# fc2 of three batches by seven products in seven sweeps, with one ring of weight tiles

## The diff under test

The first batch keeps its form. For the three others fc1 runs alone, two pairs at a time in four banks (hA, j0, hF, j1), and the whole gelu output h of a batch stays in SBUF (8 pairs x 4 blocks). Then fc2 runs as the same seven products, now over blocks of two output chunks, a half of h and a half of the tokens: one sweep over the 8 pairs for each product, two banks a sweep. Between the sweeps GpSimd forms the differences of h's blocks in place, and VectorE moves or adds the banks into x1T. The sums of weights that the products need (five blocks) are formed by GpSimd, split, and put into DRAM for each batch (`exs`). Both phases take 256 KB weight tiles from one ring of seven. The sums of x move from VectorE to GpSimd.

```diff
+H_OF = {P1: H11, P5: H12, P6: H12, P3: H22, P7: H11, P2: H21, P4: H12}
+RING = 7
+TILES = 2 * BLOCKS * PAIRS
...
-        w2s = nc.dram_tensor("w2s", (HC, P, 2, SHARED), f32, kind="Internal").ap()
-        exs = nc.dram_tensor("exs", (NB + 1, HC, P, 2, PART), f32, kind="Internal").ap()
+        w2k = nc.dram_tensor("w2k", (HC, P, 2, W), f32, kind="Internal").ap()
+        w2r = nc.dram_tensor("w2r", (HC, P, 2, W), f32, kind="Internal").ap()
+        exs = nc.dram_tensor("exs", (NB, NEX, PAIRS, P, 2, PART), f32, kind="Internal").ap()
...
+            def load_tile(b, i):
+
+                slot = i % RING
+                before = (b, i - RING) if i >= RING else (b - 1, TILES + i - RING)
+                if before[0] == 0:
+                    sp.wait_ge(fc1_done, products(0, PAIRS - 1, P4))
+                elif before[1] < 56:
+                    sp.wait_ge(fc1_done, 56 * b + before[1] + 1)
+                else:
+                    sp.wait_ge(fc2_done, fc2s(before[0], before[1] - 56, 1))
+                to = w1c[:, slot, :, :].bitcast(f32)
+                if i < 56:
+                    q, j, e = i // 14, i % 14 // 2, i % 2
+                    sp.dma_start(to, w1s[2 * q + e][:, W_OF[j], :, :]).then_inc(w_in[slot], 16)
+                    return
+                s, p = (i - 56) // PAIRS, i % PAIRS
+                if W_OF[s] in (A11, A12):
+                    sp.dma_start(to, w2k[2 * p + (W_OF[s] == A12)]).then_inc(w_in[slot], 16)
+                else:
+                    sp.dma_start(to, exs[0:b + 1:b, EX_BLOCK[W_OF[s]], p].rearrange("j p i n -> p j (i n)")
+                                 ).then_inc(w_in[slot], 16)
...
+                nc.gpsimd.tensor_tensor(h[:, p, to, :], h[:, p, a, :], h[:, p, c, :], ALU.subtract).then_inc(tsum, 1)
...
+            def unit(b, s, p):
+
+                n = 56 + s * PAIRS + p
+                slot = n % RING
+                hi_, lo_ = hs_tile(s * PAIRS + p)
+                pe.wait_ge(w_in[slot], 16 * ((b - 1) * (TILES // RING) + n // RING + 1))
+                pe.wait_ge(hslo, splits_of_h(b, s * PAIRS + p))
+                tile = w1c[:, slot, :, :].rearrange("p i n -> p (i n)")
+                for o in range(2):
...
+                    three(bank[:, :], wh, wl, hi_, lo_, p == 0 and s in FRESH, p == PAIRS - 1, s not in FRESH
+                          ).then_inc(fc2_done, 1)
...
+            for b in range(1, NB):
+                for s in range(QUADS * BLOCKS):
+                    q, i = s // BLOCKS, s % BLOCKS
+                    product_later(b, 2 * q, i)
+                    product_later(b, 2 * q + 1, i)
+                    for task in SLOT.get(s, []):
+                        job(b, "p", task)
+                for s in range(SWEEPS):
+                    for p in range(PAIRS):
+                        unit(b, s, p)
+                        for task in SW_PE.get((s, p), []):
+                            job(b, "u", task)
...
+                        if i in (P1, P5, P6):
+                            snap_later(b, p, i)
+                        else:
+                            gelu_later(b, p, {P3: 0, P7: 1, P2: 2, P4: 3}[i])
...
+                for s in range(SWEEPS):
+                    for p in range(PAIRS):
+                        split_unit(b, s, p)
+                        if p == EVAC_AT and s > 0:
+                            evacuate(b, s - 1, 0)
+                            evacuate(b, s - 1, 1)
+                        for task in SW_SIDE.get((s, p), []):
+                            task_part(b, "u", task)
...
+                        if b + 1 < NB and (s, p) in SW_XC:
+                            split_x(b + 1, SW_XC[s, p])
```

More of the change, by code:

```diff
@@ L151 @@
[L151 to L173, removed]
@@ L176, in at, with job_table, add @@
[L176 to L189, removed]
+def job_table():
+    table, turns, made = {}, [0] * 8, 0
+    def add(key, bank):
+        nonlocal made
+        made += 1
+        table[key] = (made, bank, turns[bank])
+        turns[bank] += 1
+    n = 0
+    for u in range(U_STEPS):
+        for task in FIRST_U.get(u, []):
+            if task[0] in BANK:
+                add((0, "u", task), 5 + 2 * (n % 2))
+                n += 1
+    first = [turns[5], turns[7]]
+    n = 0
+    for b in range(1, NB):
+        for s in range(QUADS * BLOCKS):
+            for task in SLOT.get(s, []):
+                if task[0] in BANK:
+                    add((b, "p", task), n % 4)
+                    n += 1
+        for s in range(SWEEPS):
+            for p in range(PAIRS):
+                for task in SW_PE.get((s, p), []):
+                    add((b, "u", task), n % 4)
+                    n += 1
+    for task, bank in zip([t for t in TAIL_ORDER if t[0] in BANK], TAIL_BANKS):
+        add((NB, "p", task), bank)
+    return table, first
@@ new lines, with w2_turn, hs_before, products @@
+JOBS, FIRST_TURNS = job_table()
+def w2_turn(n):
+    return n // W2R + 1 - HC // W2R
+def hs_before(n):
+    return {0: -2, 1: -1, 2: -3}[n] if n < HSR else n - HSR
+def products(b, p, i):
+    return p * 7 + i + 1 if b == 0 else 56 * b + (p // 2) * 14 + 2 * i + p % 2 + 1
+def thirds(b, p, k):
+    return 3 * p - 2 + k if b == 0 else 21 + (b - 1) * 24 + (p // 2) * 6 + 2 * k + p % 2 + 1
+def gelus(b, p, k):
+    return 4 * p + k + 1 if b == 0 else 32 * b + (p // 2) * 8 + 2 * k + p % 2 + 1
+def splits_of_h(b, n):
+    return n + 1 if b == 0 else 32 + (b - 1) * 56 + n + 1
@@ L192, in build, with sums_of_h, chunks, ex_set @@
+def sums_of_h(b, kind, p):
+    return (b - 1) * 32 + (kind - 1) * 8 + p + 1
+def chunks(j, k):
+    return PAIRS * j + k + 1
+def ex_set(j, k):
+    if j == 0:
+        return EX_SIDE if k == 7 else EX_HEAD
+    return k % 2
+def ex_use(j, k):
+    if j == 0:
+        return 1 if k == 7 else k + 1
+    return (j - 1) * 4 + k // 2 + 1
 def build(nc, x, tok_e, tok_t, fc1_w, fc2_w, exp_w, exp_b, W1, biases, out):
@@ L353, in wait, with job_no, bank_of, read_of @@
         def wait(eng, s, value):
-            if not (isinstance(value, int) and value <= 0):
+            if value > 0:
                 eng.wait_ge(s, value)
-        def wait_used(eng, kind, b, pos):
-            eng.wait_ge(bank_read[bank_of(kind, pos)], bank_turn(kind, b, pos) + 1)
-        def gate(eng, s, value):
-            wait(eng, s, value)
-            eng.sem_inc(passed, 1)
[L367 to L371, removed]
-            part("tail", NB)
-        def half_of(place, b):
-            return (0, b * 2) if place == "u" else (1, b * 2 + (-1))
-        def products(b, p, i):
-            return b * (PAIRS * 7) + (p * 7 + i + 1)
-        def steps(b, p, per, more):
-            return b * (PAIRS * per) + (p * per + more)
-        def stage(b, p, more):
-            return b * (PAIRS * 3) + (p * 3 + more - 3)
-        def sums_of_x(b, i):
-            return b * 8 + (i + 1)
-        def units(b, n, per=1, more=0):
-            return b * (UNITS * per) + (n * per + more)
-        def splits_of_x(b, i):
-            return b * NX + (i + 1)
-        def x_ready(kind, x_, k):
-            return HEAD_SPLITS.index((x_, k)) if kind == "first" else k * BLOCKS + X_SPLITS.index(x_)
-        def batch_of(ap, b):
-            return ap[bass.ds(b, 1)]
+        def job_no(b, place, task):
+            return JOBS[b, place, task][0]
+        def bank_of(b, place, task):
+            return jb[JOBS[b, place, task][1]]
+        def read_of(b, place, task):
+            return bank_read[JOBS[b, place, task][1]]
+        def wait_used(eng, b, place, task):
+            eng.wait_ge(read_of(b, place, task), JOBS[b, place, task][2] + 1)
+        def half_of(place, b):
+            return (0, 2 * b) if place == "u" else (1, 2 * b - 1)
+        def set_a(b, q):
+            return main[(b + q) % 2]
+        def set_f(b, q):
+            return main[(b + q + 1) % 2]
+        def one_of(ap, b):
+            return ap[bass.ds(b, 1)]
+        def hs_tile(n):
+            j = n % 4
+            if n < HS_MOVES * PAIRS:
+                return xch[:, HS_BLOCKS[j // 2], j % 2, :], xcl[:, HS_BLOCKS[j // 2], j % 2, :]
+            return hr[:, 2 * j, H22, :], hr[:, 2 * j + 1, H22, :]
         block = ctx.enter_context(nc.Block())
@@ new lines, in put_ex, with put_row @@
+            def put_ex(j, k):
+                at = ex_set(j, k)
+                sp.wait_ge(exlo, chunks(j, k) if j else chunks(0, FIRST_EX_ORDER.index(k)))
+                sp.dma_start(exs[j, :, k].rearrange("e p i n -> p e (i n)"),
+                             exo[at][:, :, :, :].rearrange("p e i n -> p e (i n)").bitcast(f32)).then_inc(ex_out[at], 16)
+            def put_row(b, c):
+                if b == NB and c in SHARED_ROWS:
+                    sp.wait_ge(shared_row, SHARED_ROWS.index(c) + 1)
+                elif b == NB:
+                    wait_used(sp, b, "p", ("pool", c))
+                else:
+                    sp.wait_ge(row_sum, (b - 1) * CH + c + 1)
+                rows = last_rows[:, c, :] if b == NB else xnhf[:, c, :]
```

(213 more changed lines are left out.)

1147 lines of the change are left out of this document (593 added, 554 removed).

## What the kernel has to compute

```python
def _L0_cond_ref(x, indices, fc1_w, fc1_b, fc2_w, fc2_b, experts_w, experts_b):
    h = jax.nn.gelu(jnp.einsum('bnd,hd->bnh', x, fc1_w) + fc1_b, approximate=False)
    shared = jnp.einsum('bnh,sh->bns', h, fc2_w) + fc2_b
    We = experts_w[indices]
    be = experts_b[indices]
    expert_x = jnp.einsum('bnh,bph->bnp', h, We) + be[:, None, :]
    return jnp.concatenate([shared, expert_x], axis=-1)
...
x = x + _L0_cond_ref(...)
x = x + _L1_cond_ref(...)   # tanh(x W1 + b1) v, masked softmax over 1024 tokens, pooled x / count
```

## Baseline

| what | before |
|---|---|
| median of 3 runs | 772.4 us (771.07 to 772.84) |
| span of the profiled execution | 769.8 us |
| TensorE busy | 760.3 us, 99%, 3474 matmuls |
| VectorE busy | 397.2 us, 52%, 691 instructions |
| ScalarE busy | 390.0 us, 51%, 678 instructions |
| GpSimd busy | 135.1 us, 18%, 200 instructions |
| DMA | 176.94 MB, mean 230 GB/s, 130716 packets |

### Its profile

How to read it: one execution, slowest core, us unless ns; L and a number is a source line. 1 busy time by engine, 2 the same in 40 slices (tenths; PEclk the granted TensorE clock), 3 DMA queues, 4 the chain that set the end, 5 groups by cost and what they waited for, 6 DMA issues and landing times.

```text
span 769.8 us, 11532 instructions
## 1 busy us (share of the span) xinstructions
PE 760.3 (99%) x3474; PEld 622.6 (81%) x3474; DVE 397.2 (52%) x691; ACT 390.0 (51%) x678; POOL 135.1 (18%) x200
## 2 busy tenths in 40 slices
PE   8999999999999999999999999999999999999996
PEld 6788888888888888888888888888888888888875
DVE  6955667572445332755445433285355533336766
ACT  6856665553546523554446632445354663244645
POOL 3273230400011121320001022050000202205002
PEclk9999999999999999999999999999999999999999
DMA  6899898877874558868786466886787556688642
GB/s 219 288 345 328 306 343 270 280 231 223 247 215 151 178 191 273 272 196 253 216 231 208 148 193 216 275 265 185 234 263 215 177 166 223 208 286 239 192 136 110
DMA packets 130716, 176.94 MB, mean 230 GB/s; under 512 B 10064, under 2 KB 97632, under 8 KB 130656
## 3 DMA queue, kind: packets, MB, share of 16 engines
q1 hardware_dynamic: 130496, 176.20, 72.7%
q0 software_dynamic: 160, 0.01, 0.0%
HBM read 136.33 MB, written 39.85 MB: 229 GB/s over the span
## 4 chain that ended last, share of the span: by engine, by line
PE 93%; issue 2%; ACT 1%; DVE 1%; DMA 1%; SPq 1%; POOL 0%; POOLq 0%; ACTq 0%
PE y L803 15%; PE y L805 15%; PE y L804 15%; PE hA L803 7%; PE hA L805 7%; PE hA L804 7%; PE hF L803 6%; PE hF L805 5%; PE hF L804 5%; PE j L910 2%; DMA xrb<-in_x 1%; PE j L875 1%; PE j L872 1%; PE j L873 1%; PE j L966 1%
## 5 line engine op out<-in xcount | busy, mean ns | idle before, releaser
L803 PE MATMUL y<-hs,w2c 128*128 128x512 f32 x512 | 200.5, 392 | 0.0
L805 PE MATMUL y<-hs,w2c 128*128 128x512 f32 x512 | 199.4, 389 | 0.0
L804 PE MATMUL y<-hs,w2c 128*128 128x512 f32 x512 | 199.3, 389 | 0.0
L803 PEld LDWEIGHTS y<-hs,w2c 128*128 128x128 f32 x512 | 96.1, 188 | 20.6 <-issue 1.0
L805 PEld LDWEIGHTS y<-hs,w2c 128*128 128x128 f32 x512 | 96.1, 188 | 20.1
L804 PEld LDWEIGHTS y<-hs,w2c 128*128 128x128 f32 x512 | 96.2, 188 | 19.7
L803 PE MATMUL hA<-xch,w1c 128*128 128x512 f32 x252 | 99.7, 395 | 1.5 <-DVE xcl L1377 0.7
L805 PE MATMUL hA<-xch,w1c 128*128 128x512 f32 x252 | 98.5, 391 | 0.0
L804 PE MATMUL hA<-xcl,w1c 128*128 128x512 f32 x252 | 98.4, 391 | 0.0
L1094 ACT ACTIVATE hst<-hst,bcol 128x512 f32<-128x512 f32 x62 | 43.9, 721 | 85.2 <-DVE hst L1583 85.2
L1377 DVE TENSOR_TENSOR hs<-gb,hs 128x512 fp32r<-128x512 f32 x64 | 43.9, 717 | 62.4 <-ACT hs L1040 62.4
(11 more groups left out here) (298 smaller groups left out, 1110.0 us busy)
## 6 DMA issues: line engine op xcount, KB each, us to landing
w2c<-w2s SPq DMA_DIRECT2D x114, 384.0 KB, 3.6
w1c<-w1s SPq DMA_DIRECT2D x24, 768.0 KB, 4.4
w2c<-exs SPq DMA_DIRECT2D x114, 128.0 KB, 4.1
w1c<-w1s SPq DMA_DIRECT2D x48, 256.0 KB, 3.5
w1c<-w1s SPq DMA_DIRECT2D x24, 512.0 KB, 4.1
x1T<-in_x SPq DMA_DIRECT2D x32, 256.0 KB, 5.8
w1s<-w1c SPq DMA_DIRECT2D x8, 768.0 KB, 4.5
w2s<-w2c SPq DMA_DIRECT2D x16, 384.0 KB, 4.4
```

The lines of the kernel that those rows point to most:

```text
L803: nc.tensor.matmul(ps, ah, bh, start=first, stop=False, skip_group_check=onto)
L804: nc.tensor.matmul(ps, ah, bl, start=False, stop=False, skip_group_check=onto)
L805: return nc.tensor.matmul(ps, al, bh, start=False, stop=last, skip_group_check=onto)
```

## A guess before measuring

It took TensorE to bound the kernel, 50.00 of 50.00 us busy where the change acts. 772 - 32 = 740 us, +7 for turns, +3 for late tiles and bunches, -1.5 for the tail: 748 us, between 738 and 761.

## Measured

Change in run time: +12.8%.

The changed kernel takes 870.65 us (median of 4 runs, 867.84 to 872.21) against 771.87 us, a ratio of 1.128 (95% interval 1.125 to 1.130). That is 99 us more, where 24 us less were forecast. The work that was to go did go: TensorE starts 3330 matmuls where it started 3474, exactly 144 fewer.

The account below looks back on a forecast made before the run.

Parts of the forecast that it names:

- all late tiles and bunched work: Whole kernel: late weight tiles, with DMA already 0.95 busy in the first fc1, and bunched VectorE work add 3 us.
- 144 matmuls saved at 0.225 us, 32 us: fc2 of three batches: 48 fewer matmuls a batch, all on the path, take 772 us to 740 us.
- The turn from fc1 to the sweeps, 2.3 us three times: At each turn, gelu and both halves of the first split run in a row before TensorE continues: +7 us.
- VectorE has 64 us of work in 76 us of a batch's sweeps: Sweeps: about 92 VectorE instructions at 0.70 us fit in 56 units of 1.35 us, enough but bunched.
- The first fc1, with the expert's weights added, costs part of 3 us: First fc1: five expert weight blocks are also written and read where DMA was 0.95 busy; within the 3 us allowance.
- The tail gives back 1 to 2 us: End of kernel: half of the last x1 is ready early, giving back 1 to 2 us.
- the ring of weight tiles refilled late, 40 us: Seven-tile ring delayed by puts in its queue: 336 waits of 0.12 us, about 788 us; slower overall 0.07.

## Review

### Why the prediction was wrong

It forecast 748 us by a sum of terms; the kernel took 870.65 us, 99 us more than the kernel before. Two causes make most of it. In the first batch, ScalarE and with it TensorE waited for pieces of the expert's weights that stood too late in the queues; with these pieces only moved earlier the kernel took 46.9 us less. In the sweeps, VectorE's splits slowed from 0.69 us to up to 1.8 us beside GpSimd's differences of h; with those differences cut to 32 of 512 columns the kernel took 44.8 us less. The forecast had put all late tiles and bunched work together at 3 us. Term by term:

**144 matmuls saved at 0.225 us, 32 us: right.** The count fell from 3474 to 3330. Where nothing holds TensorE its matmuls still start 0.226 us apart, and in a kernel with GpSimd's differences of h cut to 32 columns it was busy for all of the 81.2 us of the last batch's sweeps.

**The turn from fc1 to the sweeps, 2.3 us three times: right.** TensorE stood for 2.2 us at each of the three turns, while gelu, ScalarE's and VectorE's halves of the first split ran one after the other. After the third turn its clock also fell for seven matmuls, about 1.4 us more, which the term did not have.

**VectorE has 64 us of work in 76 us of a batch's sweeps: wrong, the first of the two main causes.** The step multiplied 92 instructions by 0.70 us, the duration with GpSimd mostly idle, and in the next sentence gave GpSimd a difference of h for many of these units, without asking what the two do to each other. VectorE's subtraction of two SBUF tiles takes 0.69 us alone and up to 1.8 us while GpSimd subtracts two SBUF tiles (1359 ns in the mean in the first four sweeps, 698 ns for such a split before). Where they met, the two engines took turns, each starting one instruction per 1.69 us, and a unit needs one split per 1.36 us. With the differences of h cut to 32 columns, and all waits and VectorE's own work kept, the kernel took 825.87 us (one execution), 44.8 us less, and VectorE's time for a batch's sweeps fell from 86.7 to 64.8 us: the 64 us of the forecast, but only without its neighbour. With the differences made by VectorE itself, 24 instructions more a batch, it took 842.26 us, still 28.4 us less. The Trainium skill states this rule in "SBUF — State Buffer", section "Who interferes with whom": VectorE with two SBUF inputs contends with a GpSimd instruction that reads SBUF, and with at most one SBUF input, outside the two-port modes, it does not. The trace agrees on both sides: VectorE's additions of a PSUM bank to an SBUF tile of h took 0.67 to 0.69 us with GpSimd at work or not. The same section of the Trainium skill calls it an exclusive lock. Here the period of a pair, 1.69 us, is less than the 0.69 + 1.29 us of the two alone, so the second did not stand for the whole of the first; the measured period decides.

The kernel before showed the effect where the two engines met, in its first fc1. The first line gives the shortest, median and longest duration of one of its splits in ns; the other two (start us, us) show the longest, 1.23 us, as the second of two that took 1.88 us together, beside GpSimd's work on 256 columns of two SBUF tiles:

```profile
L1377 DVE TENSOR_TENSOR hs<-gb,hs x64: 684/691/1229, 20.2 to 686.9; 128x512 fp32r<-128x512 f32 x64
...
65.66 1.88 DVE L1377 TENSOR_TENSOR hs<-gb,hs 128x512 fp32r<-128x512 f32 x2 [0.42 <-ACT hs L1040]
...
65.91 1.07 POOL L681 TENSOR_TENSOR stagel<-stagel,stageh 128x256 f32<-128x256 f32 x1
```

The mean of 0.70 us, by which the step priced all splits, hid this.

**The first fc1, with the expert's weights added, costs part of 3 us: wrong, the second main cause.** It priced the chunks as traffic, because DMA was 0.95 busy there before. They cost by their place in queues that run in order. ScalarE's split of a chunk stands ahead of the snap (the copy of a bank into SBUF) that frees the bank for the next product. The chunk's load was issued late in the same step, behind the weight stores, and GpSimd summed it after other work, the first one after the constants of the masks, at 54.5 us. ScalarE then stood for 17.8 us, and in the later steps TensorE stood for 3.9 to 5.5 us each time: 39.3 us in all, and more while its clock came back. With the chunk's load, store and sum only moved earlier in their queues, all work and all 183.98 MB kept, the kernel took 823.78 us, 46.9 us less, and the wait fell to 7.5 us. The first fc1 then took 134.3 us, where it was 175.8 in the changed kernel and 123.3 before; why it is still 11 us longer is open.

**The tail gives back 1 to 2 us: wrong, but small.** From the last matmul of fc2 to the end it was 28.8 us before and 28.6 us after.

**The strongest way to a slower kernel that it named, the ring of weight tiles refilled late, 40 us: that was the side of the outcome, but not its cause.** TensorE waited 8.1 us in all for tiles of the ring.

The two causes do add. With the chunks early and the differences of h made by VectorE, which keeps the computation, the kernel took 796.17 us. With the chunks early and GpSimd's differences of h and of x cut to 32 columns it took 778.4 us, 92.3 us less than the changed kernel and still 1.0098 times the kernel before. So they explain 92 of the 123 us between 748 and 871. Of the last 31 us, the profile of the kernel at 778.4 us puts about 12.7 in the first batch (192.5 us against 179.7), 8.3 in short waits for weight tiles, and about 5 in the sweeps of batches 1 and 2 (85.0 and 82.5 us, 81.2 in batch 3). These were not isolated, and they leave a few us unexplained. Even without the two causes this change does not pay here: 32 us of matmuls are saved, and at least that much is lost in places where TensorE had no gap before.

### What to carry to other kernels

A duration read from a trace holds beside the neighbours that the engine had there. When a change puts GpSimd to work on SBUF beside VectorE, price VectorE's two-SBUF-input instructions by their duration in overlap, and look for those pairs in the old trace: their longest durations tell more than the mean (1.23 us here, where the median was 0.69). When side work is added to an engine whose queue also releases TensorE, ask for each piece what it waits for and where that stands in its own queue: here one small chunk that came 17.8 us late stopped TensorE for 18 us. In a kernel at 99% TensorE, take saved matmuls as an upper bound, and list every engine whose queue was reordered before subtracting them.

### What the runs showed of the hardware

- VectorE on two SBUF tiles of 128x512: 0.69 us alone, up to 1.8 us while GpSimd works on two SBUF tiles of that size; GpSimd's own went from 1.29 us to about 1.74. One instruction of each started every 1.69 us. Beside differences of 32 columns (0.42 us each) the same split was 0.77 us in the mean.
- TensorE's clock fell after waits of 3.9 us and more. The granted clock was 0.84 from 50 to 100 us, with 34.4 us busy, and after a wait of 3.9 us seven matmuls in a row started 0.42 to 0.43 us after the one before, which is the 1.2 GHz level, before 0.226 us, that of 2.4 GHz, came back:

```profile
80.02 0.63 PE L947 MATMUL hA<-xch,w1c 128*128 128x512 f32 x1
80.45 0.63 PE L948 MATMUL hA<-xcl,w1c 128*128 128x512 f32 x1
80.88 0.63 PE L949 MATMUL hA<-xch,w1c 128*128 128x512 f32 x1
...
82.91 0.39 PE L948 MATMUL hF<-xcl,w1c 128*128 128x512 f32 x1
```

From 10 to 185 us 49 matmuls started at that slower distance, about 10 us (49 x 0.2 us) on top of the waits themselves; in the kernel before there was none after its first 10 us. The fall did not always need such a long wait: after the 2.2 us of the third turn seven matmuls came at the slower distance, with a granted clock of 0.50 from 749.0 to 751.6 us, and after the same wait at the first two turns none did.
